# Gate and up columns of a region in one matmul and one bank; biases spread by GpSimd and added by VectorE

## What was changed

`wide` now takes one matmul for a token tile and a region: the moving operand is two pieces, gate columns and up columns of the region, from the two halves of a ring slot, and the result is two pieces of one bank, so each region has a bank of its own. The units of the weights are loaded in the order gate, up, gate, up and freed in pairs. The matmuls that opened the banks with the biases are gone; the first product starts each bank. GpSimd loads each step's two bias rows and spreads them over the partitions with `partition_broadcast`. VectorE adds them (`biased`, eight adds in a step) and writes gate and up sums to SBUF; ScalarE's silu and VectorE's `gated` then work in SBUF. In the first step the expert weights' copy (`weT`) comes behind these adds on VectorE, and the transposes ahead of it behind all of `wide`.

```diff
-        bias_hi = sb("bias_hi", [12 * NE, HALF], F32R)
-        bias_lo = sb("bias_lo", [12 * NE, HALF], F32R)
-        bias = sb("bias", [P, NG, HALF], F32R)
...
+        bias_line = sb("bias_line", [1, 2, D])
...
+        bias_rows = ring[:, EARLY_SLOT, 2 * D:4 * D].rearrange("p (a n) -> p a n", a=2)
+        up_row = ring[:, SLOTS - 1, 3 * D:4 * D]
...
+        def pair_view(e, s, p, i, first, w):
+            slot, row = PLACES[raw_slot(e, s, 2 * p)] // 2, i * group_width(s % NG)
+            return ring[:, slot, :].rearrange("p (a n) -> p a n", a=2)[:, :, row + first:row + first + w]
+
+        def gate_up(r, rows, w):
+            return pair_banks[r][rows, :].rearrange("p (a n) -> p a n", a=2)[:, :, 0:w]
...
             def spread_bias(t):
...
+                w = group_width(t % NG)
+                pool.wait_ge(s_line, 32 * t + 32)
+                if t:
+                    pool.wait_ge(s_up, t)
+                for kind in range(2):
+                    nc.gpsimd.partition_broadcast(bias_rows[:, kind, 0:w], bias_line[:, kind, 0:w],
+                                                  channels=P).then_inc(s_brows, 1)
+                    pool.wait_ge(s_brows, 2 * t + kind + 1)
+                if t < LAST_STEP:
+                    load_line(t + 1)
...
             def silu_step(t, g):
-                act.wait_ge(s_unit, FREED + first_unit(t) + 4)
-                for hb in range(2):
-                    first, w = bank_start(g, hb), bank_width(g, hb)
-                    last = nc.scalar.activation(h_row[:, first:first + w], gate_banks[hb][:, 0:w], ACT.Silu)
-                last.then_inc(s_silu, 1)
+                act.wait_ge(s_gate, t + 1)
+                row = h_row[:, 0:group_width(g)]
+                nc.scalar.activation(row, row, ACT.Silu).then_inc(s_silu, 1)
...
+            def biased(e, s):
+                t, g = NG * e + s, s % NG
+                dve.wait_ge(s_unit, FREED + first_unit(t) + 8)
+                dve.wait_ge(s_brows, 2 * t + 2)
+                for kind, (dst, done) in enumerate(((h_row, s_gate), (up_row, s_up))):
+                    for r in range(REGIONS):
+                        first, w = region_start(g, r), region_width(g, r)
+                        last = nc.vector.tensor_tensor(dst[:, first:first + w], gate_up(r, slice(0, P), w)[:, kind, :],
+                                                       bias_rows[:, kind, first:first + w], ALU.add)
+                    last.then_inc(done, 1)
...
             def gated(e, s):
                 t, g = NG * e + s, s % NG
                 dve.wait_ge(s_silu, t + 1)
-                dve.wait_ge(s_unit, FREED + first_unit(t) + 8)
+                dve.wait_ge(s_up, t + 1)
...
-                    last = nc.vector.scalar_tensor_tensor(row, up_banks[regions[0] // 2][:, at_:at_ + w],
+                    last = nc.vector.scalar_tensor_tensor(row, up_row[:, first:first + w],
                                                           weD[:, r, bass.ds(e + s // NG, 1)], row, ALU.mult, ALU.mult)
...
-            def add_biases(e, s):
-                t, g = NG * e + s, s % NG
-                pe.wait_ge(s_bias[g], 64 * (e + s // NG) + 64)
-                for i in range(4):
-                    rows, w = slice(B * i, B * i + 2), bank_width(g, i % 2)
-                    last = nc.tensor.matmul(tbank[i][:, 0:w], ones_r[rows, :], bias[rows, g, 0:w], start=True, stop=False)
-                last.then_inc(s_open, 1)
-
-            def wide(e, s, j):
-                kind, g = j // 4, s % NG
-                pe.wait_ge(s_raw[raw_slot(e, s, j)], raw_loaded(e, s, j))
-                part = unit_view(e, s, j)
+            def wide(e, s, p):
+                g = s % NG
+                for j in (2 * p, 2 * p + 1):
+                    pe.wait_ge(s_raw[raw_slot(e, s, j)], raw_loaded(e, s, j))
                 for i in range(2):
-                    k = 2 * (j % 4) + i
+                    k = 2 * p + i
                     for r, blk in column_tiles():
                         first, w = region_start(g, r), region_width(g, r)
-                        at_ = first - bank_start(g, r // 2)
-                        last = nc.tensor.matmul((gate_banks, up_banks)[kind][r // 2][tile_rows(tile_place(r, blk)), at_:at_ + w],
-                                                aT[:, k, tile_rows(blk)], part[:, i, first:first + w], start=False,
-                                                stop=(k == KD - 1 and closes(r, blk)))
-                last.then_inc(s_unit, 1)
+                        last = nc.tensor.matmul(gate_up(r, tile_rows(tile_place(r, blk)), w), aT[:, k, tile_rows(blk)],
+                                                pair_view(e, s, p, i, first, w), start=(k == 0), stop=(k == KD - 1))
+                last.then_inc(s_unit, 2)
...
             def pe_step(e, s):
                 t, g = NG * e + s, s % NG
-                pe.wait_ge(s_silu, t)
-                pe.wait_ge(s_hrow, t)
-                add_biases(e, s)
                 to_columns(t - 1, s - 1)
-                for j in range(8):
-                    wide(e, s, j)
+                pe.wait_ge(s_up, t)
+                for p in range(4):
+                    wide(e, s, p)
...
-            add_biases(0, 0)
             pe.wait_ge(s_aT0, 1)
             wide(0, 0, 0)
             wide(0, 0, 1)
...
             for r in range(3):
                 last = nc.tensor.transpose(obank[0][0:NE, r * P:(r + 1) * P], weD[:, r, :], ident[:, :])
             last.then_inc(s_weT, 1)
-            wide(0, 0, 7)
             pe.wait_ge(s_wes, 1)
```

More of the change, by code:

```diff
@@ L59, in region_width @@
         return (region_start(g, r + 1) if r + 1 < REGIONS else group_width(g)) - region_start(g, r)
[L61 to L65, removed]
     def chunk_region(g, at):
@@ L147, in gnn_moe_gcn_int8_kernel @@
         dist = sb("dist", [N, 8, NE])
-        bias_hi = sb("bias_hi", [12 * NE, HALF], F32R)
-        bias_lo = sb("bias_lo", [12 * NE, HALF], F32R)
-        bias = sb("bias", [P, NG, HALF], F32R)
-        ones_r = sb("ones_r", [P, P], F32R)
+        bias_line = sb("bias_line", [1, 2, D])
+        weT = sb("weT", [NE, 3, P])
         ident = sb("ident", [P, P])
@@ L222, in gnn_moe_gcn_int8_kernel @@
         cmp = carve(N, 3 * NE * NE).rearrange("p (a e f) -> p a e f", e=NE, f=NE)
-        weT = chunked(carve(NE, 3 * P, place="ring"), P)
         csq = carve(NE, 2)
@@ L262, in gnn_moe_gcn_int8_kernel @@
         tbank, obank, sbank = bank[0:4], bank[4:6], bank[6:8]
-        gate_banks, up_banks, hT_banks = tbank[0:2], tbank[2:4], sbank
+        pair_banks, late_banks, hT_banks = tbank, tbank[2:4], sbank
         acc_bank = obank
@@ L323, in gnn_moe_gcn_int8_kernel @@
         s_hrow = sem("s_hrow")
[L324 to L329, removed]
+        s_line = sem("s_line")
+        s_brows = sem("s_brows")
+        s_gate = sem("s_gate")
+        s_up = sem("s_up")
         s_hT0 = sem("s_hT0")
@@ L361, in gnn_moe_gcn_int8_kernel @@
         O_GCN, O_INT8 = 2 * LG, 2 * LG + 2
[L363 to L372, removed]
         ROW_LOADS = 16 * len(VECTORS)
@@ L440, in raw_loaded, with unit_kind @@
             return 16 * (12 * NG // RAW * e + (first_unit(s) + j) // RAW + 1)
+        def unit_kind(j):
+            return DOWN if j >= 8 else (GATE, UP)[j % 2]
+        def pair_view(e, s, p, i, first, w):
[3 more added lines that the diff above has]
+            return pair_banks[r][rows, :].rearrange("p (a n) -> p a n", a=2)[:, :, 0:w]
         def down_chunks(g, q):
@@ L448, in unit_view @@
         def unit_view(e, s, j):
-            kind, r, rows = j // 4, raw_slot(e, s, j), P
+            kind, r, rows = unit_kind(j), raw_slot(e, s, j), P
             if kind == DOWN:
@@ L534, in load_unit @@
             def load_unit(e, s, j):
-                t, kind = NG * e + s, j // 4
+                t, kind = NG * e + s, unit_kind(j)
                 g = s - 1 if kind == DOWN else s % NG
@@ L548, in load_unit @@
                     c0, w = GROUPS[g][0] * P, group_width(g)
-                    k0 = 2 * (j % 4) * P
+                    k0 = 2 * (j // 2) * P
                     src = (Wg, W1)[kind][s // NG:NE][e, k0:k0 + 2 * P, c0:c0 + w].rearrange("(k p) w -> p k w", p=P)
@@ L630, in late_loads, with load_line @@
                 nc.gpsimd.dma_start(b2_sb, b2).then_inc(s_small, 16)
[L632 to L637, removed]
-                    for hb in range(2):
[L639 to L644, removed]
-            def spread_bias(t):
[L648 to L655, removed]
+            def load_line(t):
+                e, g = t // NG, t % NG
+                c, w = GROUPS[g][0] * P, group_width(g)
+                for kind, v in enumerate((bg, b1)):
+                    nc.gpsimd.dma_start(bias_line[:, kind, 0:w], v[e:e + 1, c:c + w]).then_inc(s_line, 16)
+            def spread_bias(t):
+                w = group_width(t % NG)
[8 more added lines that the diff above has]
+                    load_line(t + 1)
```

(52 more changed lines are left out.)

## The program it belongs to

```python
D, H, E = 1024, 2736, 8
xs = layernorm(x)                        # 96 x 1024
...
we = jnp.zeros((T, E), dtype=x.dtype).at[jnp.arange(T)[:, None], sel].add(w)
out = jnp.zeros_like(xs)
for e in range(E):
    h = jax.nn.silu(xs @ Wg[e] + bg[e]) * (xs @ W1[e] + b1[e])
    out = out + we[:, e:e + 1] * (h @ W2[e] + b2[e])
```

## The kernel as it stood

| | us |
|---|---|
| median of 3 runs (lowest, highest) | 936.27 (935.98, 937.11) |
| the profiled execution, its own time | 932.78 |
| its span | 931.1 |
| TensorE busy with matmuls | 888.9 (95%) |
| TensorE weight loads (beside the matmuls) | 622.7 (67%) |
| VectorE, ScalarE, GpSimd busy | 214.0, 97.0, 119.7 |

### Profiler output for the unedited kernel

One profiled execution on the slowest core, in us unless ns is written; L12 is line 12 of the kernel. 1 busy time (PEld: TensorE's weight loads), 2 busy tenths in 40 slices (PEclk: granted clock), 3 DMA queues, 4 the chain that ended last, 5 costly groups with the idle time before them and its releaser, 6 DMA issues.

```text
span 931.1 us, 33049 instructions
## 1 busy us (share of the span) xinstructions
PE 888.9 (95%) x15348; PEld 622.7 (67%) x15348; DVE 214.0 (23%) x344; ACT 97.0 (10%) x185; POOL 119.7 (13%) x209
## 2 busy tenths in 40 slices
PE   5979887999999999999999999999999999999997
PEld 5979764557756765677568556765686567656776
DVE  6883932221002100210111011101110210021025
ACT  1111251101000100010001000100010001000100
POOL 3670002011100110011001100110011110000000
PEclk9979798999999999999999999999999999999999
DMA  9999973599999999999999999999999999999400
GB/s 283 342 273 256 291 272 109 224 371 407 382 375 367 405 379 363 386 405 381 351 397 406 380 338 405 407 378 331 399 407 385 354 403 406 382 347 403 175 1 18
DMA packets 120720, 310.63 MB, mean 334 GB/s; under 512 B 10784, under 2 KB 48032, under 8 KB 120592
## 3 DMA queue, kind: packets, MB, share of 16 engines
q1 hardware_dynamic: 103440, 295.33, 85.9%
q10 hardware_dynamic: 13248, 12.59, 5.3%
q0 software_dynamic: 3904, 0.68, 0.6%
HBM read 307.80 MB, written 0.39 MB: 331 GB/s over the span
## 4 chain that ended last, share of the span: by engine, by line
PE 87%; DVE 4%; POOL 3%; DMA 2%; issue 2%; ACTq 1%; ACT 1%; SPq 0%; POOLq 0%
PE bank L1485 50%; PE bank L1503 25%; PE bank L1512 3%; PE bank L1344 2%; PE bank L1332 2%; DMA ring<-in_L_gnn_wv_dram 2%; POOL ring L682 1%; POOL ring L683 1%; PE bank L1611 1%; PE bank L1472 1%; ACTq L746 1%; PE bank L1297 1%; DMA ring<-in_L_gnn_wq_dram 1%; DVE wt L1040 0%; DVE ring L1040 0%
## 5 line engine op out<-in xcount | busy, mean ns | idle before, releaser
L1485 PE MATMUL bank<-ring,aT 128*32 128x256 f32 (+2 forms) x9216 | 464.3, 359 | 5.8 <-issue 5.8
L1485 PEld LDWEIGHTS bank<-ring,aT 128*32 128x32 f32 x9216 | 304.3, 110 | 159.5 <-issue 17.5
L1503 PE MATMUL bank<-ring,hT 128*32 128x256 f32 (+1 forms) x4080 | 230.2, 379 | 1.6 <-issue 1.6
L1503 PEld LDWEIGHTS bank<-ring,hT 128*32 128x32 f32 (+1 forms) x4080 | 149.1, 110 | 75.8 <-issue 6.9
L1171 DVE SCALAR_TENSOR_TENSOR h_row<-bank,weD,h_row 128x256 f32<-128x256 f32 (+3 forms) x72 | 34.0, 528 | 347.7 <-PE bank L1485 347.7
L654 POOL DMA_DIRECT2D bias<-bias_hi x48 | 29.0, 610 | 520.5 <-PE bank L1472 445.6
L1185 DVE COPY hT<-bank 128x512 f32<-128x512 f32 (+1 forms) x23 | 14.0, 610 | 212.4 <-PE bank L1512 212.4
L827 ACT COPY hT<-bank 128x512 f32<-128x512 f32 x23 | 13.5, 586 | 417.7 <-PE bank L1512 417.7
L1332 PE MATMUL bank<-aT,wt 128*128 128x96 f32 x384 | 50.9, 301 | 0.7 <-DVE aT L928 0.7
L1332 PEld LDWEIGHTS bank<-aT,wt 128*128 128x128 f32 x384 | 50.1, 217 | 1.2 <-DVE aT L928 1.0
L821 ACT ACTIVATE h_row<-bank 128x512 f32<-128x512 f32 (+2 forms) x48 | 23.8, 548 | 207.7 <-PE bank L1485 207.7
(11 more groups left out here) (209 smaller groups left out, 394.3 us busy)
## 6 DMA issues: line engine op xcount, KB each, us to landing
ring<-in_L_ffn_W_dram SPq DMA_DIRECT2D x144, 1024.0 KB, 12.6
ring<-in_L_ffn_Wg_dram SPq DMA_DIRECT2D x64, 1024.0 KB, 11.5
ring<-in_L_ffn_Wg_dram SPq DMA_DIRECT2D x32, 688.0 KB, 15.5
ring<-in_L_ffn_W_dram SPq DMA_DIRECT2D x32, 688.0 KB, 13.1
ring<-in_L_gnn_wo_dram SPq DMA_DIRECT2D x2, 2048.0 KB, 17.3
arena<-in_L_ffn_rhs_dram SPq DMA_DIRECT2D x8, 512.0 KB, 14.2
ring<-in_L_gnn_W_dram SPq DMA_DIRECT2D x32, 128.0 KB, 5.7
ring<-in_L_ffn_W_dram SPq DMA_DIRECT2D x8, 512.0 KB, 14.3
```

The lines of the kernel that those rows point to most:

```text
L1485: last = nc.tensor.matmul((gate_banks, up_banks)[kind][r // 2][tile_rows(tile_place(r, blk)), at_:at_ + w], aT[:, k, tile_rows(blk)], part ...
L1503: last = nc.tensor.matmul(b[tile_rows(tile_place(r, blk)), cut], h[rows, at_, tile_rows(slot)], part[rows, i, r * WIDE:(r + 1) * WIDE], st ...
```

## A guess before measuring

The prediction took TensorE to bound the expert stage, its time going by columns streamed. Its terms, -9.5 (bias matmuls) - 2.5 (narrow steps) + 3.5 (first step) = -8.5 us, gave 927.8 us, range 921 to 935 us.

## Measured

Change in run time: -1.7%.

The kernel after the change took 918.99 us (median of 4 runs, 917.48 to 920.73) against 936.12 us (934.92 to 937.11): ratio 0.9832, 95% interval 0.9807 to 0.9856. It is 17 us faster, outside the predicted range of 921 to 935 us and about twice the forecast gain. The profiled executions lie 14.0 us apart in span; the one of before (932.78 us) was quick for its kernel.

What follows compares the result with a forecast made beforehand.

Steps and rivals of the forecast that it cites:

- The part on full steps: In `wide`, full steps: halving the matmuls leaves the streamed columns as they are, so these steps gain nothing.
- the term of 2.5 us: In narrow steps: half as many short instructions take back about 0.3 us a step, 2.5 us over 8 steps.
- The stretch that the prediction read: A narrow group, 219.53 to 235.25 us: 15.7 us taken, where the columns streamed would give 15.0 us.
- the prediction's own 20.7 us: Time of a full group's gate and up columns, read as showing that time goes by columns streamed.
- The bias matmuls: On TensorE's path before the transposes: 0.44 us a full step, 0.37 us a narrow one; 9.5 us removed over all.
- The added work: Adds and `gated`, some 5 us after the last up column: covered by `down` in all steps but the first.
- Single prices: Adds of 256 columns about 0.4 us each, `gated` 1.5 us, GpSimd's two spreads 1.8 us each and hidden.
- 3.5 were forecast: Step 0: TensorE waits about 2.5 us net for adds, weight copy and bank opening, perhaps 1 us more at lower clock.
- The strongest rival for a slower kernel: In `wide`: two-piece 512-column matmuls stream slower than two of 256; 3% costs 13.6 us, about 941 us; slower 0.10.

## Review

### Why the kernel gained twice what was forecast

**The main cause.** The largest part of the gain is the end of TensorE's waits for its own instructions in the eight narrow steps, those of 688 columns: 11.7 us. In the kernel before TensorE stood still eleven times for 0.57 to 1.61 us in these steps, from one matmul's start to the next, and between step 1 and the end of the experts it did so for more than 0.55 us nowhere else. Each time it went on 1.33 to 1.59 us after a packet of the instruction queue had landed. With the kernel before, and only the bytes of its expert weight loads halved, these steps fell from 28.0 to 29.2 us to 27.1 us, their sum from 223.05 to 211.35 us, the other steps stayed the same to 0.02 us in sum, and the kernel took 923.6 us instead of 935.9. With the change made, but each merged matmul taken apart again, the waits came back (narrow steps of 27.8 to 28.4 us, 929.7 us), and with half the weight bytes they went away again although not one instruction was saved (26.7 us). Merging halves the instructions of `wide`, so one packet lasts twice as long there, and the narrow step became 26.57 us every time.

**The step that failed.** The prediction held that TensorE has no idle time worth naming, that time goes by the columns streamed, and that halving the matmuls leaves the columns as they are and so gives nothing in full steps and 2.5 us in narrow ones. The part on full steps is right but for 0.19 us a step. The step that failed is the term of 2.5 us: it took the narrow steps' excess for a small cost of short matmuls, of 0.7 us a step of which 0.3 would come back. The excess was a wait for instructions, 1.4 us a step on average (28.5 against 27.1 us over whole steps), and all of it came back, 11.7 us. The stretch that the prediction read, 219.53 to 235.25 us, holds one of the waits itself: 0.84 us from 233.64 us. Without it some 14.9 us are left, by subtraction, where the columns gave 15.0 (15.1 by the prediction's own 20.7 us); with half the weight bytes the same stretch took 14.71 us (400.00 to 414.71). Other waits fell in `down`, which that reading left out. The sign was in the trace of the kernel before: step times of 27.99 to 29.17 us for equal work, and waits marked "issue", 5.8 us at `wide` and 1.6 us at `down`, with pauses of over 0.55 us in narrow steps alone. Their 7.4 us are too few: the profile draws each matmul 0.27 to 0.38 us long while the next starts some 0.04 us after it, so the last one covers the beginning of each stall. From one matmul's start to the next the eleven stalls add up to 11.2 us, near the 11.7 us that halving the bytes returned.

The Trainium skill, "Runtime: NRT & Kernel Launch", section "Instruction fetch mechanics", says that instructions are refilled in blocks of 16 KiB, 256 of them, through a DMA queue of the sequencer's own. The trace agrees: 120 packets of 16,384 bytes for 30,696 matmuls and weight loads. The same section says that the fetch is hidden because instructions are dispatched more slowly than they are brought. This case differs: in narrow steps 128 pairs were used in 5.2 us, packets came 6.1 to 6.2 us apart beside the full weight traffic, and TensorE stood still. The measurement decides.

**The bias matmuls** on TensorE's path were forecast at 0.44 us a full step and 0.37 us a narrow one, 9.5 us. Between the kernel before and the changed one with its matmuls apart, both with half the bytes in each weight load, the steps lost 0.36 and 0.31 us (full) and 0.40 us (narrow), 7.8 us in all. These two kernels differ also in the order of the loads, the banks and VectorE's adds, so that all 7.8 us are the bias matmuls' is argued and not shown. On that reading the term was right in kind and 1.7 us too large. Why it was too large was not isolated.

**Merging, apart from the waits for instructions,** gave 0.19 us in each full and 0.15 us in each narrow step, 3.9 us, measured between the changed kernel and the same with its matmuls apart, both with half the weight bytes. The prediction had nothing for it in full steps. The merged form ends its `wide` earlier by that much; what in the array makes it so was not isolated.

**The added work** was judged rightly in its effect. The adds, the silu and the products were forecast to hide behind `down` in all steps but the first, and they do: from step 1 on none of TensorE's waits is for VectorE. Single prices were off and cost nothing: the adds took 0.39 us each on average (0.4 forecast), the three products 2.79 us in a full step of the loop (1.5 forecast), GpSimd's spreads 1.26 us each on average (1.8 forecast). In the first step TensorE waits 2.9 us for the copy of the expert weights behind the eight adds, and at the lower clock that follows (0.50 from 185 to 188 us) the six matmuls behind the wait take 3.78 us instead of 1.98. From the transposes of the normalised tokens to those of step 1 it is 33.23 us instead of 30.03: 3.2 us, where 3.5 were forecast.

**What was not foreseen** is that the quicker TensorE runs into the rate of the transfers. Three late steps of the changed kernel took 5.9 us longer than their like: 3.5 us of waits for weights and the lower clock behind the longest of them. With half the weight bytes in the changed kernel these waits are gone, and the 23 steps from the transposes of step 1 to the last ones take 672.25 us instead of 677.79, 5.5 us less (the first of them came out 0.35 us longer). The kernel before took 695.65 us for them, so the change takes 23.4 us from this loop and gives 5.5 us of it back.

The sum closes on the profiled spans: -11.7 (instructions) - 7.8 (biases) - 3.9 (fewer matmuls otherwise) + 5.5 (late weights) + 3.2 (first step) = -14.7; +0.75 us ahead of the expert stage and -0.1 us behind it make the -14.0 us between 931.1 and 917.1. The medians differ by 17.1 us; the other 3.1 us are that the profiled execution of before was quick (932.78 against a median of 936.12 us), and that isn't explained further.

**The strongest rival for a slower kernel** named in the forecast, a merged matmul in two pieces streaming 3% slower, did not occur: 192 of them in a full step take 20.81 us where 384 of half the width took 20.93. (Its 3% was taken of 454 us; the page has 464.3 us of matmuls in `wide`, which changes nothing.)

**What stays open.** Halving the weight bytes relieves the instruction queue and everything else that the transfers touch. That the waits were for instructions and not for late weights rests on three things: the stalls lie whole packets of 127 or 128 matmuls apart; a packet lands 1.33 to 1.59 us before each resume; and the changed kernel, with the same loads, has none of them in narrow steps when its matmuls are merged and has them when they are apart. Where the packets lose their time was not tested. Their own transfer took nearly as long with half the weight bytes as with all (medians of 0.97 and 1.08 us), so the loss lies mostly between the packets.

### What to carry to other kernels

Where TensorE runs many short float32 matmuls while the DMA engines are full, compare the use of instructions (here 128 pairs of weight load and matmul in 5.2 us) with the spacing of the packets of the instruction queue, and look for equal steps of unequal length and for "issue" waits one packet apart. Fewer, wider matmuls then gain more than their columns say. And once a bound is lifted, price the next one: here the weights came at 408 GB/s, and a wait of 2 us cost 4 through the clock.

### What the runs showed of the hardware that was not expected

- TensorE can starve for instructions: eleven stalls of 0.57 to 1.61 us in eight narrow steps, and none with half the weight traffic. In the kernel before, packets came no closer than 6.0 us apart in the steps while the weights were loaded at the full rate, and with half the bytes the closest were 3.9 us apart. At the end of the loop of the kernel before, where the DMA share had fallen to 0.24 (871 to 875 us), they came 3.8 and 4.6 us apart.
- A wait for weights of 2.10 us in a long stretch of matmuls was followed by some 4 us at a granted clock of 0.57, while the instruction stalls of up to 1.61 us in the kernel before left it at 1.00.
- VectorE's products from SBUF took 1.52 us for three in the first step, and 2.79 us in a later one, where GpSimd spread the next biases at the same time. The Trainium skill, "SBUF — State Buffer", section "Who interferes with whom", says that a VectorE instruction with two SBUF inputs contends with a GpSimd instruction that reads SBUF; the trace agrees, with these two lengths. It cost nothing here, as `down` covers it. Rows of the kernel after's timeline (VectorE and GpSimd):

```profile
184.38 1.52 DVE L1152 SCALAR_TENSOR_TENSOR h_row<-ring,weD,h_row 128x256 f32<-128x256 f32 x3
...
302.71 2.01 POOL L640 PARTITION_BROADCAST ring<-bias_line  x2 [25.70 <-DVE ring L1140]
302.73 2.79 DVE L1152 SCALAR_TENSOR_TENSOR h_row<-ring,weD,h_row 128x256 f32<-128x256 f32 x3 [0.20 <-DVE ring L1140]
```
